# Row maxima of the attention scores from 32-row strips, four heads at once

## The chip, the cores and the metric

One core of one Trainium2 chip (trn2) runs the whole kernel. The metric is the device time of one launch in microseconds (us). Times are the median of several runs; they are not the profile's span, which is a little shorter.

## The reference

Input x has 16 batches of 512 tokens with 128 features. Four layers follow each other, each added to its input after a layer norm: attention with a relative position bias ("aa"), a mixture of 8 experts (top 2), attention without bias ("ab"), the experts again. What the change touches is the attention, 16 heads of 8 dimensions:

```python
q = shape(hidden_states @ Wq + bq)      # (B, 16 heads, S, 8)
k = shape(hidden_states @ Wk + bk)
v = shape(hidden_states @ Wv + bv)
scores = jnp.einsum('bhqd,bhkd->bhqk', q * scale, k)
scores = scores + position_bias * 8.0    # first attention only
attn = jax.nn.softmax(scores, axis=-1)
ctx_out = jnp.einsum('bhqk,bhkd->bhqd', attn, v)
return ctx_out @ Wo + bo
```

## The kernel before, in words

The program is `attention_phase` (aa), `ffn_phase`, `attention_phase` (ab), `ffn_phase`. Only `attention_phase` and its helper `setup_bias` (aa only) change.

**Precision by parts.** q and k are fp32. Each is split into three bf16 parts (high, middle, last), and a product of q and k is the sum of nine bf16 products. For each head the parts lie one under the other in a stack: `q_stack` and `k_stack` hold 72 rows of products (9 x 8 dimensions), 12 rows of the constant part of the bias (zero rows in ab), zero rows up to 96, and three rows with the negative row maximum in three bf16 parts against rows of ones. One matmul over 99 rows (L518) thus gives score minus row maximum for 128 keys x 512 queries, and ScalarE's exponential (L589) reads it from PSUM. In aa GpSimd multiplies the band near the diagonal by its bias factors (L625, L627).

**Stages.** A batch goes through four stages, and one step of the loop works on four batches at once: "front" for batch s+2 (normalize, transpose x, project q, k, v, split q and k, store the parts to DRAM), "A" for batch s+1 (row maxima), "B" for batch s (scores, exponentials, value products), "tail" for batch s-1 (last heads, output projection, residual). Steps run from -2 to 16; the loop is unrolled by two.

**Slots.** A step has 16 slots, one for each head in A and B. In a slot TensorE (the last `step` of the tensor block, L499 to L527) issues for c = 0 to 3: a maxima matmul of A (L510: 96 rows, 128 queries x 512 keys, into bank c of the four banks of `a_ps`), a score matmul of B (L518, into one of the two banks of `b_ps`), and once in the slot the value products (`value_products`, L494): four fp32 matmuls of 9 columns each, in four column strips of the array, for one quarter of the keys of the group of four heads before. They stand behind c = 1, in slots 0, 4, 8 and 12 behind c = 3. Before c = 0 and c = 2 the A matmuls wait until VectorE has taken the maxima of the same pair of banks of the slot before (`max_taken`); a B matmul waits until ScalarE has read the bank two scores back (`exp_done`). VectorE's `reduce_max` (L750) takes one pair of banks at a time, two in a slot.

**The spare bank.** All other results of TensorE go through one PSUM bank, `spare`. An order written out by hand says at the end of which slot it is used, and at which slot and pair (VectorE) or tile (ScalarE) it is read:

```python
SPARE_USES = [
    (1, "xT", "front"), (2, "max_hi", "B"), (3, "q", "front"), (4, "heads2", "tail"), (5, "k", "front"),
    (6, "heads3", "tail"), (7, "v", "front"), (8, "outT", "tail"), (9, "max_lo", "A"), (10, "y", "tail"),
    (12, "heads0", "B"), (14, "heads1", "B"),
]
```

A use waits until the use before has been read (`use_spare`, L426, waits for `spare_free`). ScalarE reads xT at (2, 1), q at (4, 1), k at (6, 1), outT at (9, 1). VectorE reads in pieces: of max_hi piece 1 at (3, 0) frees the bank, of heads2 piece 1 at (5, 0), of heads3 piece 1 at (7, 0), v at (7, 1), of max_lo piece 1 at (10, 0), of y piece 0 at (11, 1), of heads0 and heads1 piece 1 at (13, 0) and (15, 0). Each piece stands behind the `reduce_max` of its slot and pair on VectorE's queue. The neighbours: L659 (max piece 1), L700 (heads piece 1), L675 (v), L684 (copy of the values), L727 (copy of mean and variance). ScalarE copies the finished heads (L573) at the start of slots 0, 4, 8, 12.

**DMAs.** SP issues them in a fixed order (`step` of the sync block): the parts are stored to DRAM (L409), a wait, then the stacks are loaded by halves of eight heads, each half as three DMAs for k (L385) and nine for q (L388), and the maxima are put into their three rows (L394). Both stacks exist twice; batch s+1's halves are loaded while batch s's are read.

## Time and profile before

| what | value |
|---|---|
| median of 3 runs | 3073.25 us (3068.41 to 3075.96) |
| profiled execution, its span (the page gives no other time of it) | 3065.2 us |
| TensorE (PE) busy | 2544.0 us, 83% |
| VectorE (DVE) busy | 1969.0 us, 64% |
| ScalarE (ACT) busy | 1729.2 us, 56% |
| GpSimd (POOL) busy | 1144.2 us, 37% |
| DMA | 205.59 MB, mean 67 GB/s |

The page lists one execution. A busy share is an average over phases with different limits, so for a change in the attention the views that count are the busy times in a window of one step, and the timeline, where each row has start, duration, engine, line, operands, and in brackets how long the engine was idle before and what released it. PE is TensorE's matmuls, PEld its weight loads, SPq the queue that issues DMAs.

### The profile page before, as it was taken

What the parts mean: (1) busy time and instruction counts of PE and PEld (TensorE: products, weight loads), DVE (VectorE), ACT (ScalarE), POOL (GpSimd) and SP (SyncE); (2) the same over time, 40 slices, a digit from 0 to 9 for tenths busy, and PEclk for the clock granted to TensorE, in tenths of its full rate; (3) what the DMA queues carried; (4) which work ended last, traced back from release to release, by engine and by line L of the source; (5) the groups of instructions that cost most, each with busy time, mean ns of one, the idle gap of its engine ahead of it and who ended that gap; (6) DMA issues with size and microseconds to landing.
All of it is one profiled execution on the core that took longest, in us unless ns stands there. A gap on an engine that the chain in (4) does not pass through costs nothing. (4 is left out here: it accounts for less than half of the span.)

```text
span 3065.2 us, 56977 instructions
## 1 busy us (share of the span) xinstructions
PE 2544.0 (83%) x15144; PEld 1266.7 (41%) x15145; DVE 1969.0 (64%) x3815; ACT 1729.2 (56%) x3979; POOL 1144.2 (37%) x1180
## 2 busy tenths in 40 slices
PE   1499999999999865899806999999999997499983
PEld 0123223323333254888701333333333324488872
DVE  3588788888798453233376887787788864432244
ACT  0167667667677623565502767777667774165651
POOL 2156556556555527470751100100001000665246
PEclk9899999999999967999956999999999997599996
DMA  7221111221121022231313121221221202133234
GB/s 188 74 58 61 51 58 47 63 58 47 54 57 53 2 74 81 88 110 57 100 35 83 56 63 51 61 60 48 65 58 49 63 17 62 56 103 96 76 85 116
DMA packets 251546, 205.59 MB, mean 67 GB/s; under 512 B 45200, under 2 KB 230640, under 8 KB 251376
## 3 DMA queue, kind: packets, MB, share of 16 engines
q1 hardware_dynamic: 235008, 170.35, 19.8%
q0 software_dynamic: 16384, 33.59, 3.5%
q14 instruction: 106, 0.87, 0.1%
q8 instruction: 48, 0.79, 0.1%
HBM read 128.23 MB, written 73.62 MB: 66 GB/s over the span
## 5 line engine op out<-in xcount | busy, mean ns | idle before, releaser
L750 DVE TENSOR_REDUCE ab_row_max<-ab_a_ps 128x2 f32<-128x1024 f32 x512 | 619.6, 1218 | 170.8 <-PE ab_a_ps L510 165.9
L589 ACT ACTIVATE aa_probs<-aa_b_ps 128x512 f32<-128x512 f32 x1024 | 558.2, 598 | 301.5 <-PE aa_b_ps L518 298.6
L750 DVE TENSOR_REDUCE aa_row_max<-aa_a_ps 128x2 f32<-128x1024 f32 x512 | 616.5, 1214 | 135.8 <-PE aa_a_ps L510 115.1
L589 ACT ACTIVATE ab_probs<-ab_b_ps 128x512 f32<-128x512 f32 x1024 | 557.9, 598 | 258.3 <-PE ab_b_ps L518 255.4
L625 POOL TENSOR_TENSOR aa_probs<-aa_probs,aa_band 128x576 f32<-128x576 f32 x256 | 360.3, 1407 | 404.8 <-ACT aa_probs L589 404.6
L1293 ACT ACTIVATE f_hiddenT<-f_up_ps,f_small_cols 128x128 f32<-128x128 f32 x1192 | 340.9, 368 | 226.5 <-PE f_down_ps L1248 214.1
L510 PE MATMUL aa_a_ps<-aa_k_stack,aa_q_stack 96*128 96x512 bf16 x1024 | 403.9, 401 | 54.0 <-DVE aa_row_max L750 39.0
L518 PE MATMUL ab_b_ps<-ab_q_stack,ab_k_stack 99*128 99x512 bf16 x1024 | 394.6, 388 | 32.9 <-ACT ab_probs L589 28.6
L510 PE MATMUL ab_a_ps<-ab_k_stack,ab_q_stack 96*128 96x512 bf16 x1024 | 399.6, 397 | 23.9 <-DMA ab_q_stack<-ab_parts_q 14.3
L518 PE MATMUL aa_b_ps<-aa_q_stack,aa_k_stack 99*128 99x512 bf16 x1024 | 396.7, 390 | 17.6 <-ACT aa_probs L589 13.4
L1239 PE MATMUL f_up_ps<-f_xsT,f_w_now 128*128 128x128 f32 x2384 | 339.2, 287 | 25.3 <-DVE f_w_now L1439 22.9
L1168 POOL DMA_INDIRECT f_row_space<-results_dram,f_slot_of x256 | 245.9, 961 | 301.3 <-DMA results_dram<-f_ys 224.8
L1239 PEld LDWEIGHTS f_up_ps<-f_xsT,f_w_now 128*128 128x128 f32 x2384 | 301.0, 198 | 43.9 <-issue 28.6
L1248 PE MATMUL f_down_ps<-f_w,f_hiddenT 128*128 x2384 | 315.2, 276 | 3.6 <-ACT f_hiddenT L1293 3.6
L1150 POOL DMA_INDIRECT sorted_dram<-f_row_space,f_slot_of x256 | 251.4, 982 | 147.5 <-issue 77.4
L1248 PEld LDWEIGHTS f_down_ps<-f_w,f_hiddenT 128*128 128x128 f32 x2384 | 290.2, 192 | 4.7 <-issue 4.7
L1445 DVE TENSOR_TENSOR f_ys<-f_down_ps,f_b_rows 128x128 f32<-128x128 f32 x298 | 86.3, 290 | 311.1 <-PE f_down_ps L1248 310.5
L494 PE MATMUL aa_o_ps<-aa_probs,aa_v_aug 128*9 128x512 f32 x2048 | 275.5, 612 | 6.4 <-POOL aa_probs L627 4.1
L494 PE MATMUL ab_o_ps<-ab_probs,ab_v_aug 128*9 128x512 f32 x2048 | 273.6, 608 | 1.5 <-ACT ab_heads_raw L573 1.5
L1439 DVE COPY f_w_now<-f_w 128x512 f32 x298 | 133.2, 449 | 196.2 <-issue 98.3
L604 POOL TENSOR_TENSOR ab_rest<-ab_proj,ab_q_parts 128x512 f32<-128x512 f32 x16 | 18.5, 1157 | 632.5 <-ACT ab_q_parts L538 632.5
L510 PEld LDWEIGHTS aa_a_ps<-aa_k_stack,aa_q_stack 96*128 96x128 bf16 x1024 | 100.1, 100 | 322.8 <-issue 143.1
(235 smaller groups left out, 2450.3 us busy)
## 6 DMA issues: line engine op xcount, KB each, us to landing
f_xs<-sorted_dram SPq DMA_DIRECT2D x298, 64.0 KB
results_dram<-f_ys SPq DMA_DIRECT2D x298, 64.0 KB
aa_k_stack<-aa_parts_k SPq DMA_DIRECT2D x96, 192.0 KB
aa_q_stack<-aa_parts_q SPq DMA_DIRECT2D x288, 64.0 KB
ab_k_stack<-ab_parts_k SPq DMA_DIRECT2D x96, 192.0 KB
ab_q_stack<-ab_parts_q SPq DMA_DIRECT2D x288, 64.0 KB
f_w<-in_L_ffn_w SPq DMA_DIRECT2D x32, 256.0 KB, 6.1
aa_parts_q<-aa_q_parts SPq DMA_DIRECT2D x16, 384.0 KB, 2.3
```

The source lines that it names most:

```text
L494: last = nc.tensor.matmul(o_ps[32 * j:32 * j + V_COLS, :], v_aug[which][:, c, h, :], probs[:, h % (2 * GROUP), c, :], start=(c == 0), stop ...
L510: last = nc.tensor.matmul(a_ps[:, c, :], q_stack[1 - par][0:A_ROWS, slot, c * P:(c + 1) * P], k_stack[1 - par][0:A_ROWS, slot, :], start=T ...
L518: nc.tensor.matmul(b_ps[:, c % 2, :], k_stack[par][0:B_ROWS, slot, c * P:(c + 1) * P], q_stack[par][0:B_ROWS, slot, :], start=True, stop=T ...
L589: nc.scalar.activation(probs[:, slot % (2 * GROUP), c, :], b_ps[:, c % 2, :], ACT.Exp).then_inc(exp_done, 1)
L625: nc.gpsimd.tensor_tensor(first, first, table, ALU.mult)
L750: nc.vector.reduce_max(row_max[:, TILES * slot + 2 * i:TILES * slot + 2 * i + 2], a_ps[:, 2 * i:2 * i + 2, :], AX.X).then_inc(max_taken, 1)
L1150: nc.gpsimd.indirect_dma_start(out=xs_dram[c % 2], in_=x_norm[:, CHUNK_START[c] + t, :], in_offset=None, out_offset=bass.IndirectOffsetOnA ...
L1168: nc.gpsimd.indirect_dma_start(out=result(c, i, t), out_offset=None, in_=ys_dram[c % 2], in_offset=bass.IndirectOffsetOnAxis(ap=slots(c, i ...
L1239: last = nc.tensor.matmul(up_ps[:, parity, span], w1_now[:, parity, span], xsT[:, parity, :], start=True, stop=True)
L1248: last = nc.tensor.matmul(down_ps[:, parity, 0:EMBD], hiddenT[:, parity, f * P:(f + 1) * P], w2_sb[:, bass.ds(e, 1), f, :].rearrange("p o ...
L1293: last = nc.scalar.activation(hiddenT[:, parity, span], up_ps[:, parity, span], ACT.Relu, bias=b1_cols[:, bass.ds(e, 1), f])
L1439: nc.vector.tensor_copy(w1_now[:, parity, :], w1_sb[:, bass.ds(e, 1), :].rearrange("p o n -> p (o n)")).then_inc(w1_ready, 1)
```

## The change

The row maxima (A) are no longer computed from the 96-row stacks. They get strips of their own: for head 4g + j, rows 32j to 32j + 24 of `q_strip` and `k_strip` hold three bf16 products (high x high, high x middle, middle x high), in aa with four more rows for the constant bias; four heads lie side by side in the 128 rows. A slot computes, for four heads and one quarter of the queries, four matmuls of 24 (aa: 28) rows in four row strips of the array, into the four banks of `a_ps`; they all stand behind the slot's four scores and value products, ahead of the slot's use of the spare bank. The scores (B) keep the 99-row stacks. These exist once instead of twice, and each half is loaded when the scores of that half of the batch before are done. To load q's rows in three DMAs instead of nine, q's parts are stored three times to DRAM; the strips' terms are stored too. The strips exist twice. The tables of the spare bank, of VectorE's and of ScalarE's pieces do not change.

```diff
@@ SP: what a step loads and stores
                 def load_stacks(which, h):
...
                     for i in range(PARTS):
+                        rows = slice(i * PARTS * HEAD_DIM, (i + 1) * PARTS * HEAD_DIM)
+                        q_rows = q_dram[which][i].rearrange("(h d) j n -> (d j) h n", d=HEAD_DIM)
+                        sp.dma_start(k_stack[rows, heads, :], k_rows[:, heads, :]).then_inc(stack_loaded[h], 16)
+                        sp.dma_start(q_stack[rows, heads, :], q_rows[:, heads, :]).then_inc(stack_loaded[h], 16)
+
+                def load_strips(which):
+
+                    for j in range(GROUP):
+                        rows = slice(STRIP * j, STRIP * j + STRIP_ROWS)
+                        for strip, drams in ((q_strip, strip_dram[0]), (k_strip, strip_dram[1])):
+                            src = drams[which].rearrange("(g j d) t n -> j (d t) g n", j=GROUP, d=HEAD_DIM)
+                            sp.dma_start(strip[which][rows, :, :], src[j]).then_inc(strip_loaded, 16)
+
+                def store_parts(which):
+
+                    q_parts, q_terms = parts[0], strip_dram[0][which]
+                    for j in range(PARTS):
+                        dst = q_dram[which].rearrange("i e j n -> e i j n")[:, :, j, :]
+                        sp.dma_start(dst, q_parts[:]).then_inc(parts_stored, 16)
+                    twice = [P, 2, SEQ]
+                    sp.dma_start(q_terms[:, 0:2, :], q_parts[:, 0:1, :].broadcast_to(twice)).then_inc(parts_stored, 16)
+                    sp.dma_start(q_terms[:, 2:3, :], q_parts[:, 1:2, :]).then_inc(parts_stored, 16)
+
+                def store_k_parts(which):
+                    k_parts, k_terms = parts[1], strip_dram[1][which]
+                    twice = [P, 2, SEQ]
+                    sp.dma_start(k_dram[which], k_parts[:]).then_inc(parts_stored, 16)
+                    sp.dma_start(k_terms[:, 0:3:2, :], k_parts[:, 0:1, :].broadcast_to(twice)).then_inc(parts_stored, 16)
+                    sp.dma_start(k_terms[:, 1:2, :], k_parts[:, 1:2, :]).then_inc(parts_stored, 16)
...
                 def step(st, par, on):
+                    if on("B"):
+
+                        wait(sp, b_full, st.at(lambda s: HEADS * TILES * s))
+                        load_stacks(par, 1)
+                        store_max(1, st.at(lambda s: 6 * s + 6))
+                        wait_apart(sp, stack_loaded[1], st.at(lambda s: 16 * per_half * (s + 1)), passed)
                     if on("A"):
 
-                        wait(sp, b_full, st.at(lambda s: HEADS * TILES * s))
-                        load_stacks(1 - par, 1)
+                        wait(sp, b_full, st.at(lambda s: HEADS * TILES * s + half * TILES))
+                        load_stacks(1 - par, 0)
+                    if on("front"):
+                        sp.wait_ge(parts_ready, st.at(lambda s: 2 * (s + 2) + 1))
+                        store_parts(par)
+                        sp.wait_ge(parts_ready, st.at(lambda s: 2 * (s + 2) + 2))
+                        store_k_parts(par)
+                        wait_apart(sp, parts_stored, st.at(lambda s: 16 * per_store * (s + 3)), passed)
+
+                        wait(sp, a_full, st.at(lambda s: PAIRS * (s + 1)))
+                        load_strips(par)
...
@@ TensorE
+                def maxima_scores(st, par, slot):
+
+                    g, c = slot // TILES, slot % TILES
+                    for j in range(GROUP):
+                        if j % 2 == 0:
+                            wait(pe, max_taken, st.at(lambda s: PAIRS * (s + 1) + 2 * slot + j // 2 - 1))
+                        rows = slice(STRIP * j, STRIP * j + strip_rows)
+                        last = nc.tensor.matmul(a_ps[:, j, :], q_strip[1 - par][rows, g, c * P:(c + 1) * P],
+                                                k_strip[1 - par][rows, g, :], start=True, stop=True)
+                        if j % 2 == 1:
+                            last.then_inc(a_full, 1)
...
                         for c in range(TILES):
-                            if on("A"):
-                                if c % 2 == 0:
-
-                                    wait(pe, max_taken, st.at(lambda s: PAIRS * (s + 1) + 2 * slot + c // 2 - 1))
-                                last = nc.tensor.matmul(a_ps[:, c, :],
-                                                        q_stack[1 - par][0:A_ROWS, slot, c * P:(c + 1) * P],
-                                                        k_stack[1 - par][0:A_ROWS, slot, :], start=True, stop=True)
-                                if c % 2 == 1:
-                                    last.then_inc(a_full, 1)
                             if on("B"):
...
                             if c == (TILES - 1 if slot % GROUP == 0 else 1):
                                 value_products(st, par, on, slot)
+                        if on("A"):
+                            maxima_scores(st, par, slot)
                         for at, what, stage in SPARE_USES:
...
@@ VectorE
-                                nc.vector.reduce_max(row_max[:, TILES * slot + 2 * i:TILES * slot + 2 * i + 2],
+                                g, c = slot // TILES, slot % TILES
+                                by_head = row_max[:].rearrange("p (h t) -> p h t", t=TILES)
+                                nc.vector.reduce_max(by_head[:, GROUP * g + 2 * i:GROUP * g + 2 * i + 2, c],
                                                      a_ps[:, 2 * i:2 * i + 2, :], AX.X).then_inc(max_taken, 1)
```

In the setup the second stack is no longer cleared (in ab one `memset` less on VectorE, L326, and one less on GpSimd; in aa two less on GpSimd), VectorE writes the one set of rows of ones that is left, and in aa the constant rows are loaded into one stack (four DMAs) and into eight strip regions of each strip pair (sixteen DMAs) instead of into two stacks (eight DMAs).

## Rows read from the trace of the kernel before

**Rows 1.** The page, busy time by engine.

```profile
PE 2544.0 (83%) x15144; PEld 1266.7 (41%) x15145; DVE 1969.0 (64%) x3815; ACT 1729.2 (56%) x3979; POOL 1144.2 (37%) x1180
```

**Rows 2.** Windows: length; busy PE, PEld, DVE, ACT, POOL; granted clock; DMA share, GB/s.

```profile
621.47:677.58 56.11, 54.06 (x303) 18.11 (x302) 50.03 (x69) 40.28 (x77) 33.60 (x36) 1.00 0.20 57
...
2122.22:2176.70 54.48, 53.85 (x303) 18.07 (x302) 45.35 (x69) 40.29 (x78) 4.64 (x4) 1.00 0.20 59
2176.70:2235.54 58.84, 55.48 (x303) 18.20 (x302) 45.53 (x69) 40.49 (x77) 4.64 (x4) 0.97 0.18 55
```

**Rows 3.** Groups by line: busy us, mean ns, then idle before and releasers.

```profile
L750 DVE TENSOR_REDUCE ab_row_max<-ab_a_ps 128x2 f32<-128x1024 f32 x512 | 619.6, 1218 | 170.8 <-PE ab_a_ps L510 165.9 <-DVE mv_all L727 2.9
...
L589 ACT ACTIVATE ab_probs<-ab_b_ps 128x512 f32<-128x512 f32 x1024 | 557.9, 598 | 258.3 <-PE ab_b_ps L518 255.4
...
L684 DVE COPY aa_v_aug<-aa_v_stage 128x576 f32<-128x576 f32 x16 | 20.3, 1268 | 0.0
```

**Rows 4.** Timeline of TensorE in that ab step: start, duration, line, operands.

```profile
2126.09 0.38 PE L510 MATMUL ab_a_ps<-ab_k_stack,ab_q_stack 96*128 96x512 bf16 x1
2126.30 0.38 PE L518 MATMUL ab_b_ps<-ab_q_stack,ab_k_stack 99*128 99x512 bf16 x1
2126.61 1.05 PE L494 MATMUL ab_o_ps<-ab_probs,ab_v_aug 128*9 128x512 f32 x8
2127.59 0.39 PE L510 MATMUL ab_a_ps<-ab_k_stack,ab_q_stack 96*128 96x512 bf16 x1
...
2128.48 0.60 PE L432 MATMUL ab_spare<-ident,ab_x_norm 128*128 128x128 f32 x4
2128.91 0.38 PE L510 MATMUL ab_a_ps<-ab_k_stack,ab_q_stack 96*128 96x512 bf16 x1
...
2134.82 1.02 PE L458 MATMUL ab_spare<-ab_x_normT,ab_w 128*128 128x512 f32 x2
2135.68 0.38 PE L510 MATMUL ab_a_ps<-ab_k_stack,ab_q_stack 96*128 96x512 bf16 x1
```

**Rows 5.** Timeline of a score and its exponential, then behind the loop's branch.

```profile
2125.86 0.38 PE L518 MATMUL ab_b_ps<-ab_q_stack,ab_k_stack 99*128 99x512 bf16 x1
...
2126.28 1.09 ACT L589 ACTIVATE ab_probs<-ab_b_ps 128x512 f32<-128x512 f32 x2 [0.92 <-PE ab_b_ps L518]
...
2179.92 0.59 ACT L573 COPY ab_heads_raw<-ab_o_ps 128x512 f32<-128x512 f32 x1 [2.63 <-issue]
...
2180.40 2.17 ACT L589 ACTIVATE ab_probs<-ab_b_ps 128x512 f32<-128x512 f32 x4
...
2181.06 0.39 PE L518 MATMUL ab_b_ps<-ab_q_stack,ab_k_stack 99*128 99x512 bf16 x1 [2.96 <-ACT ab_probs L589]
```

**Rows 6.** Timeline of slot 3: VectorE's maxima, the piece of max_hi.

```profile
2134.19 0.27 DVE L659 SCALAR_TENSOR_TENSOR ab_max_rest<-ab_spare,ab_max_parts 32x128 f32<-32x128 f32 x1
2134.39 0.38 PE L510 MATMUL ab_a_ps<-ab_k_stack,ab_q_stack 96*128 96x512 bf16 x1
...
2134.80 1.23 DVE L750 TENSOR_REDUCE ab_row_max<-ab_a_ps 128x2 f32<-128x1024 f32 x1 [0.35 <-PE ab_a_ps L510]
...
2135.94 0.20 DVE L663 CAST ab_max_parts<-ab_max_rest 32x128 bf16<-32x128 f32 x1
```

**Rows 7.** Groups by line: weight loads of ab, 9 and 128 columns.

```profile
L510 PEld LDWEIGHTS ab_a_ps<-ab_k_stack,ab_q_stack 96*128 96x128 bf16 x1024 | 99.5, 99 | 288.0 <-issue 164.6 <-DVE ab_row_max L750 56.0 <-DMA ab_q_stack<-ab_parts_q 14.6
...
L494 PEld LDWEIGHTS ab_o_ps<-ab_probs,ab_v_aug 128*9 128x9 f32 x2048 | 30.8, 88 | 90.1 <-issue 87.2 <-ACT ab_probs L589 2.9
```

**Rows 8.** Timeline of SP: half a stack's twelve loads, then the maxima's store.

```profile
656.60 0.31 SPq L385 DMA_DIRECT2D aa_k_stack<-aa_parts_k  x1
...
664.66 1.85 SPq L394 DMA_DIRECT2D aa_q_stack<-aa_max_parts  x3
```

**Rows 9.** Timeline of VectorE in ab's setup.

```profile
1596.62 3.47 DVE L326 MEMSET ab_q_stack<- 32x4096 f32 x1 [0.80 <-issue]
```

**Rows 10.** Busy times of a maxima-only stretch of ab.

```profile
1660.00:1674.00 14.00, 11.85 (x24) 1.66 (x25) 14.00 (x16) 0.00 (x0) 0.00 (x0) 0.50 0.44 112
```

More of the change, by code:

```diff
@@ L25 @@
 MAX_ROW = 96
-A_ROWS = MAX_ROW
 B_ROWS = MAX_ROW + PARTS
+STRIP = 32
+STRIP_TERMS = 3
+STRIP_ROWS = STRIP_TERMS * HEAD_DIM
 BAND = P + MAX_DISTANCE
@@ L377, in load_stacks @@
                 def load_stacks(which, h):
+                    heads = slice(h * half, (h + 1) * half)
+                    k_rows = k_dram[which].rearrange("(h d) j n -> (d j) h n", d=HEAD_DIM)
                     for i in range(PARTS):
-                        row = i * PARTS * HEAD_DIM
-                        rows = slice(row, row + PARTS * HEAD_DIM)
-                        heads = slice(h * half, (h + 1) * half)
-                        k_rows = parts_dram[1].rearrange("(h d) j n -> (d j) h n", d=HEAD_DIM)
@@ L384, in load_stacks @@
-                        q_rows = parts_dram[0].rearrange("(h d) j n -> d j h n", d=HEAD_DIM)
-                        sp.dma_start(k_stack[which][rows, heads, :], k_rows[:, heads, :]).then_inc(stack_loaded[h], 16)
-                        for j in range(PARTS):
-                            dst = q_stack[which][row + j:row + j + PARTS * (HEAD_DIM - 1) + 1:PARTS, heads, :]
-                            sp.dma_start(dst, q_rows[:, i, heads, :]).then_inc(stack_loaded[h], 16)
-                def store_max(which, h, count):
+                        rows = slice(i * PARTS * HEAD_DIM, (i + 1) * PARTS * HEAD_DIM)
@@ L404, in step @@
                     if on("A"):
-                        wait_apart(sp, stack_loaded[1], st.at(lambda s: 16 * per_half * (s + 2)), passed)
+                        store_max(0, st.at(lambda s: 6 * (s + 1) + 3))
+                        wait_apart(sp, stack_loaded[0], st.at(lambda s: 16 * per_half * (s + 2)), passed)
                     if on("front"):
-                        for i in range(2):
-                            sp.wait_ge(parts_ready, st.at(lambda s: 2 * (s + 2) + i + 1))
-                            sp.dma_start(parts_dram[i], parts[i][:]).then_inc(parts_stored, 16)
@@ L410, in step @@
-                        wait_apart(sp, parts_stored, st.at(lambda s: 32 * (s + 3)), passed)
-                        wait(sp, b_full, st.at(lambda s: HEADS * TILES * s + half * TILES))
-                        load_stacks(par, 0)
-                    if on("A"):
-                        store_max(1 - par, 0, st.at(lambda s: 6 * (s + 1) + 3))
-                    if on("front"):
-                        wait_apart(sp, stack_loaded[0], st.at(lambda s: 16 * per_half * (s + 3)), passed)
+                        wait_apart(sp, strip_loaded, st.at(lambda s: 16 * per_strip * (s + 3)), passed)
@@ L822, in _ @@
                 sp.wait_ge(const_stored, 16)
-                sp.wait_ge(stacks_filled, 2)
-                sp.wait_ge(q_filled, 2)
+                sp.wait_ge(stacks_filled, 1)
+                sp.wait_ge(q_filled, 1)
                 sp.wait_ge(tiles_marked, 2)
-                for which in range(2):
-                    sp.dma_start(q_stack[which][CONST_ROW:CONST_ROW + PARTS * TILES, :, :],
-                                 const_dram.rearrange("h r q -> r h q")).then_inc(rows_loaded, 16)
-                    for i in range(PARTS):
-                        row = CONST_ROW + i * TILES
-                        heads = tile_is.rearrange("p (o q) -> p o q", o=1).broadcast_to([TILES, HEADS, SEQ])
-                        sp.dma_start(k_stack[which][row:row + TILES, :, :], heads).then_inc(rows_loaded, 16)
@@ L833, in _ @@
-                sp.wait_ge(rows_loaded, 16 * 2 * (1 + PARTS))
+                every = tile_is.rearrange("p (o q) -> p o q", o=1)
+                sp.dma_start(q_stack[CONST_ROW:CONST_ROW + PARTS * TILES, :, :],
+                             const_dram.rearrange("h r q -> r h q")).then_inc(rows_loaded, 16)
+                for i in range(PARTS):
+                    row = CONST_ROW + i * TILES
+                    sp.dma_start(k_stack[row:row + TILES, :, :],
+                                 every.broadcast_to([TILES, HEADS, SEQ])).then_inc(rows_loaded, 16)
@@ new lines, in _ @@
+                firsts = const_dram.rearrange("(g j) r q -> j r g q", j=GROUP)
+                for which in range(2):
+                    for j in range(GROUP):
+                        rows = slice(STRIP * j + STRIP_ROWS, STRIP * j + STRIP_ROWS + TILES)
+                        sp.dma_start(q_strip[which][rows, :, :], firsts[j, 0:TILES]).then_inc(rows_loaded, 16)
+                        sp.dma_start(k_strip[which][rows, :, :],
+                                     every.broadcast_to([TILES, GROUPS, SEQ])).then_inc(rows_loaded, 16)
@@ L853, in _ @@
                                         pattern=[[-1, SEQ]], channel_multiplier=P).then_inc(tiles_marked, 1)
-                for i in range(2):
-                    nc.gpsimd.memset(words(q_stack[i][64:MAX_ROW]), 0.0).then_inc(q_filled, 1)
+                nc.gpsimd.memset(words(q_stack[64:MAX_ROW]), 0.0).then_inc(q_filled, 1)
             @block.scalar
```

58 lines of the change are left out of this document (32 added, 26 removed).

## Prediction

> **What bounds the kernel now.** The page comes first: TensorE is busy 83% of the span, more than any other engine [rows 1]. The slices show two stretches at nine tenths or more, the two attention phases (aa and ab), and between and behind them the expert phases, which the change does not touch. So I read one steady batch step of each attention phase with the busy times by window, from the last exponential of one batch to that of the next [rows 2]. A step is 54.48 us in ab and 56.11 us in aa; every second one, behind a branch of the loop, is 4 to 5 us longer, which I leave as it is. In ab TensorE is busy 53.85 of 54.48 us, VectorE 45.35, ScalarE 40.29: TensorE bounds it. In aa VectorE has 50.03 of 56.11, as GpSimd works beside it. The groups behind these times are the maxima, 32 a step at 1.22 us, and the exponentials, 64 a step at 0.60 us [rows 3].
>
> The order on TensorE is in the timeline [rows 4]. A bf16 matmul follows another after 0.21 to 0.22 us. Behind a score matmul the value products begin after 0.31 (0.09 for turning from the whole array to column strips), and after their start the next matmul begins 0.98 later. Four fp32 transposes take 0.43, a projection 0.86. A slot now is eight bf16 matmuls and the value products, 8 x 0.22 + 0.09 + 0.98 = 2.83, plus its use of the spare bank.
>
> **The change, part by part.** Four maxima matmuls of a slot become four strips in four banks, behind the slot's score matmuls. *The block.* If strips overlap as the four column strips of the value products do, it costs 0.22; if one waits for the other, 4 x 0.22, some 0.87. Between them decides the weight load: a load of 128 bf16 columns lasts 99 ns, one of 9 columns 88 ns [rows 7], so most of it is a fixed delay and loads can follow each other closely. I take 0.30, near the lower end, plus 0.10 to turn the array back; the turn into it costs 0.09, as it does now. The Trainium skill, "TensorE: Matmul & The Clock Gate", in its part on packing small matmuls, gives 3.07 times for four row strips of 512 columns; 0.87 / 3.07 would be 0.28 and the sum some 8 us lower. No row here shows row strips.
>
> *TensorE's own work* for a slot: two scores 0.22 + 0.31, value products 0.98, two scores 0.22 + 0.31, block and turn 0.40: 2.44. A step has 16, 39.0 us, and six sets of transposes at 0.43, four projections (q, k, v, y) at 0.86 and 0.2 for two small transposes: 6.2. Together 45.2. That alone would be a gain of 9 us a step, and it does not arrive, for three reasons.
>
> *Waits on ScalarE.* The maxima matmuls no longer fill the time between scores. A score starts, its exponential starts 0.42 later [rows 5]; exponentials follow after 0.54 (four in 2.17), and a score two further starts 0.06 after the end of the older exponential (2180.40 + 0.60 to 2181.06). In twelve slots the value products cover this. In slots 0, 4, 8 and 12 they stand behind all four scores: scores start at 0, 0.22, 1.06 and 1.60, value products at 1.91, the block at 2.89 instead of 2.04. Four times 0.85 is 3.4: 48.6. The copy of the heads (0.59 [rows 5]) opens the same slots; ahead of slots 0 and 12, where no use of the spare bank gives ScalarE time, it pushes the first exponential and all behind it by 0.75: 1.5, to 50.1. The other ScalarE pieces (x transposed, q, k and their high and middle parts, output transposed) push the next slot by 0.2 to 0.6 in five slots: 1.7, to 51.8. The last two terms come from a chain that I wrote out slot by slot.
>
> *The hand-over of the spare bank* is the dearest term. The table of uses stays as it is: q ends slot 3, k slot 5, v slot 7, y slot 10, and each waits until the use before it is free. VectorE frees it in pieces (3, 0), (5, 0), (7, 0) and (10, 0): behind the first maximum of the same slot. Now the first maxima pair of a slot is computed at its start, 2.8 us ahead of the use, and the wait is covered: in the timeline q starts 0.43, two matmuls, behind the slot's last maxima matmul (2134.39 to 2134.82 [rows 4, 6]). In the changed kernel the pair is computed right ahead of the use. Its second strip starts about 0.04 behind the block's start, the maximum 0.41 after that (2134.39 to 2134.80), the piece behind it 1.14 later and takes 0.27 [rows 6], the release 0.06: 1.92 from the block's start, where TensorE would be free after 0.40. So TensorE stands for 1.52, four times a step: 6.1, to **57.9** us in ab against 54.48. The other uses (slots 1, 2, 4, 6, 8, 9, 12, 14) are freed by ScalarE or a slot earlier and find the bank free. VectorE's 45.35 fit into 57.9. In aa copying v takes 1.27 us [rows 3], just ahead of slot 7, and delays v's hand-over by 0.6: 58.5 against 56.11.
>
> *Sum over steps.* Thirteen steps of each phase hold every stage: ab 13 x 3.4 = 45, aa 13 x 2.4 = 31. The first batch step lacks the stage of the batch before (one stall instead of four): +0.5 each. The last with maxima lacks the front (one stall): about -2.9 each. The last step has no maxima: nothing. The step ahead of the first scores, maxima alone, is bound by VectorE (14.00 of 14.00 us busy [rows 10]); the block now comes in later behind the projections: +2.5 each. Sum +76.
>
> *Setup.* ab clears one q stack less on VectorE, which everything there waits for: 3.47 + 0.80 = 4.3 us less [rows 9]. In aa sixteen small DMAs replace the second set of four large ones ahead of the phase: twelve issues more at 0.31 to 0.67 [rows 8] are +4 to +8, and the large set's transfer that goes is a gain of about that size, an estimate; taken as 0, kept as plus or minus 8.
>
> *DMAs.* A step would issue 34 instead of 32 from SP, of 5.4 instead of 3.1 MB. Half a stack (twelve DMAs, 1152 KB) takes 8.06 us of issue [rows 8], 143 KB/us; an issue there takes 0.31 (the first) to 0.67 (the mean), so six need two to four. The stores of q and k (2304 KB), a wait for them, eight strip loads (768 KB) and the store of the maxima queue behind each other from slot 8 on. k's last part is ready some 34 us into the step, so the strips are loaded at about 47 and the maxima stored at 51, before the next step begins at 57.9. Cost 0, covered by the second half of the step. Without that cover it would be the lateness itself, third rival. Half 1, loaded at the step's start into the single stack, is needed at slot 8, some 31 us later: covered.
>
> Together 76 - 4 = +72. The profiled execution's span is 3065.2 us, 8 below the median of 3073.25 of the runs; 3065.2 + 72 + 8 = **3145**.
>
> **Rivals.** *1. Faster: the bank's hand-overs stay covered, and VectorE becomes the bound.* Then ab stands at the 51.8 from above (-2.7), aa at slots in which VectorE's share exceeds TensorE's, some 54.5 (-1.6); with -6 at the ends and -4 of setup that is -66: 3007. For it: TensorE's own 45.2 us would lie below VectorE's 45.35 and 50.03. Against it: the order of reduce and piece in slots 3, 5, 7, 10. It decides if q starts within 0.5 us of the block's end. The Trainium skill, "TensorEngine Tiling (Array Packing)", in its section on the PSUM bottleneck, says that emptying PSUM can become the bound once tiling speeds TensorE up; that is this rival. Chance 0.11.
> *2. The strips run one after the other* (the change does not do what it says): 0.57 more a block, 9.1 a step, 30 steps: 3145 + 273 = 3418. Chance 0.04.
> *3. The strip loads are late.* At 143 KB/us the 4.2 MB from slot 8 on take 29.5 us and land some 60 us into the step; 3 us more in 26 steps: 3223. Chance 0.06.
> *4. TensorE's clock falls to 1.2 GHz in the stalls*, as it stood in the maxima-only stretch, granted 0.50, where TensorE waits for VectorE between pairs [rows 10]; 1.5 us more at each of 104 stalls: 3301. Against it: in the steady ab step the grant is 1.00 though TensorE already waits here and there [rows 2]. Chance 0.05.
> *5. Stalls and savings cancel:* if two of the four stalls were half covered and the block cost 0.22, a step is as long as now: 3073. Chance 0.06.
>
> **How the numbers follow.** The forecast has 0.68. Its own bounds: a block of 0.22 gives -33, of 0.40 +42; the terms from the written-out chain are good to 1 us a step, 26 us. The range 3068 to 3240 holds the forecast with these, rival 3 (3223) and rival 5 (3073); outside lie rivals 1, 2 and 4, together 0.20. A measurement of this kernel tells about 0.3%, 9 us, from no change. Faster 0.11 (rival 1), same 0.06 (rival 5), slower 0.83 (the rest).
>
> **What would show it.** Right: an ab step near 58 us and an aa step near 58.5; q, k, v, y each starting 1.9 us behind the first strip of their slot, with VectorE's piece as releaser; TensorE's busy time in an ab step near 46; strips starting within 0.1 us of each other; the block 2.9 us behind the slot's first score in slots 4, 8, 12. Wrong: strips 0.2 apart; q, k, v, y close behind the strips; an ab step below 54; waits of TensorE on strip or maxima stores.

## The result and the profile after

The changed kernel takes 3276.06 us (median of 4 runs, 3255.49 to 3285.64) against 3074.22 us: ratio 1.0667, 95% interval 1.0631 to 1.0703. It is slower, as forecast, but by 202 us instead of 72, outside the range. The profiled executions differ by 218.7 us (span 3283.9 against 3065.2).

The page of the changed kernel, busy times, granted clock by slice, and groups:

```profile
PE 2505.0 (76%) x15144; PEld 1181.5 (36%) x15145; DVE 1900.7 (58%) x3814; ACT 1723.7 (52%) x3979; POOL 1132.9 (34%) x1175
...
PEclk9999889888898975999955998989898999589997
...
L797 DVE TENSOR_REDUCE ab_row_max<-ab_a_ps 128x2 f32<-128x1024 f32 x512 | 614.1, 1216 | 287.6 <-PE ab_a_ps L545 286.8
...
L634 ACT ACTIVATE ab_probs<-ab_b_ps 128x512 f32<-128x512 f32 x1024 | 558.1, 599 | 369.9 <-PE ab_b_ps L561 368.4
```

No engine got more work [rows 1, 3], and the busy shares fell: VectorE's idle time ahead of its maxima rose from 170.8 to 287.6 us, ScalarE's ahead of its exponentials from 258.3 to 369.9. What was lost is waiting. The steps show it; windows as in [rows 2], from the last exponential of one batch to that of the next (length; busy PE, PEld, DVE, ACT, POOL; granted clock; DMA share, GB/s), two of aa, two of ab:

```profile
276.69:336.60 59.91, 49.26 (x304) 14.49 (x302) 46.08 (x69) 40.08 (x78) 33.85 (x36) 1.00 0.38 94
473.43:545.30 71.87, 54.32 (x303) 15.33 (x302) 46.16 (x69) 40.27 (x77) 33.82 (x36) 0.88 0.33 78
2290.33:2353.34 63.01, 53.67 (x304) 16.10 (x302) 44.83 (x70) 40.08 (x78) 4.90 (x4) 0.92 0.37 88
2612.57:2672.86 60.29, 50.34 (x304) 14.89 (x302) 44.69 (x70) 40.00 (x78) 4.77 (x4) 0.97 0.39 93
```

In none of these four is an engine busy for nine tenths. The first row is the one full step of aa with the clock at full all the way: 59.91 against 56.11. In ab no full step is without low clock; the last row is the shortest. The second row, behind the loop's branch, has a granted clock of 0.88; as the clock stands either at 2.4 or at 1.2 GHz, that is 71.87 x 0.12 x 2 = 17 us at the low level. So worked out for each of the 13 full steps (those that hold every stage) of a phase, and averaged:

| kernel, us | aa step | of it at low clock | ab step | of it at low clock |
|---|---|---|---|---|
| before | 58.48 | 3.2 | 56.33 | 1.6 |
| changed | 67.21 | 13.7 | 64.11 | 11.3 |

The differences, 8.73 and 7.78, times 13 are 214.6 of the 218.7 us. The expert phases are as they were.

In the kernel before, the clock falls ten times in these 26 steps, each time at the loop's branch, in or behind a wait of TensorE of 2.9 to 3.9 us. One of them, before: TensorE all but idle, and 0.89 us later at low clock with TensorE busy throughout:

```profile
2178.09:2181.06 2.97, 0.01 (x2) 0.01 (x1) 2.25 (x5) 1.14 (x3) 0.00 (x0) 1.00 0.41 124
2181.95:2185.36 3.41, 3.41 (x12) 0.47 (x11) 1.16 (x2) 1.22 (x3) 0.00 (x0) 0.50 0.52 128
```

In the changed kernel it falls 66 times, and more than half of these falls lie in steps that are not behind the branch, where no wait of TensorE lasts longer than 1.50 us.

What the forecast called its dearest term stands in the timeline of slot 3 of an ab step (columns as in [rows 4]):

```profile
2370.52 0.40 PE L545 MATMUL ab_a_ps<-ab_k_strip,ab_q_strip 24*128 24x512 bf16 x4
...
2370.95 1.23 DVE L797 TENSOR_REDUCE ab_row_max<-ab_a_ps 128x2 f32<-128x1024 f32 x1 [0.32 <-PE ab_a_ps L545]
...
2372.09 0.27 DVE L704 SCALAR_TENSOR_TENSOR ab_max_rest<-ab_spare,ab_max_parts 32x128 f32<-32x128 f32 x1
...
2372.42 1.18 PE L497 MATMUL ab_spare<-ab_x_normT,ab_w 128*128 128x512 f32 x2 [1.50 <-DVE ab_max_rest L704]
```

Four strips together last 0.40, hardly more than one matmul of [rows 4]: they overlap. The first pair of maxima starts 0.43 behind the start of the block, the piece of max_hi stands behind it on VectorE's queue, and the projection of q starts 1.90 behind the block's start after 1.50 of idling. Before, q started 0.43 behind the slot's last maxima matmul [rows 4, 6]. The waits of TensorE by releaser (us in total, times, longest) name the same pieces:

```profile
PE aa_spare L513 <- DVE aa_max_rest L704: 21.0, 14, 1.5
PE ab_spare L513 <- DVE ab_max_rest L704: 21.0, 14, 1.5
PE aa_spare L497 <- DVE aa_max_rest L704: 20.9, 14, 1.5
PE ab_spare L497 <- DVE ab_max_rest L704: 20.3, 14, 1.5
PE aa_spare L497 <- DVE aa_heads_out L745: 16.8, 13, 1.4
PE ab_spare L494 <- DVE ab_heads_out L745: 15.7, 13, 1.3
PE ab_spare L497 <- DVE ab_heads_out L745: 14.9, 13, 1.5
PE ab_a_ps L545 <- DMA ab_k_strip<-ab_k_strip_dram: 13.9, 1, 13.9
PE aa_spare L494 <- DVE aa_heads_out L745: 13.5, 13, 1.0
```

The eight rows of the spare bank add up to 144 us. They do not show the whole delay of v in aa, as TensorE there waits within the block first, for VectorE's second pair of maxima:

```profile
306.27 0.39 PE L545 MATMUL aa_a_ps<-aa_k_strip,aa_q_strip 28*128 28x512 bf16 x2
307.38 0.39 PE L545 MATMUL aa_a_ps<-aa_k_strip,aa_q_strip 28*128 28x512 bf16 x2 [0.72 <-DVE aa_row_max L797]
308.81 0.94 PE L494 MATMUL aa_spare<-aa_w,aa_x_normT 128*128 128x128 f32 x6 [1.04 <-DVE aa_heads_out L745]
```

From the block's start to v are 2.54 us; in the same step it is 1.89 to 1.91 for q, k and y. TensorE waits for the strips once in a phase, ahead of the first maxima, and never in a steady step.

What the forecast did not have is seen in slots 0 and 1 of a step:

```profile
2161.74 1.90 PE L533 MATMUL ab_o_ps<-ab_probs,ab_v_aug 128*9 128x512 f32 x8
...
2165.08 1.05 PE L533 MATMUL ab_o_ps<-ab_probs,ab_v_aug 128*9 128x512 f32 x8
```

The same eight value products last 1.90 in the first slot and 1.05 in the next: the first stand at 1.2 GHz (granted 0.50 from 2161.74 to 2163.50).

### The profile page after: what moved, and what is told of

Read it like the earlier page. It is cut to its first block and busy times, and to the rows that moved or that the text cites. A ratio compares the mean times of both kernels' runs of the same rounds, so it can differ in the third digit from the quotient of the medians.

```text
span 3283.9 us, 57128 instructions
## 1 busy us (share of the span) xinstructions
PE 2505.0 (76%) x15144; PEld 1181.5 (36%) x15145; DVE 1900.7 (58%) x3814; ACT 1723.7 (52%) x3979; POOL 1132.9 (34%) x1175
## 5 line engine op out<-in xcount | busy, mean ns | idle before, releaser
L797 DVE TENSOR_REDUCE ab_row_max<-ab_a_ps 128x2 f32<-128x1024 f32 x512 | 614.1, 1216 | 287.6 <-PE ab_a_ps L545 286.8
L634 ACT ACTIVATE ab_probs<-ab_b_ps 128x512 f32<-128x512 f32 x1024 | 558.1, 599 | 369.9 <-PE ab_b_ps L561 368.4
L561 PE MATMUL ab_b_ps<-ab_q_stack,ab_k_stack 99*128 99x512 bf16 x1024 | 357.4, 413 | 64.9 <-ACT ab_probs L634 51.1
L561 PE MATMUL aa_b_ps<-aa_q_stack,aa_k_stack 99*128 99x512 bf16 x1024 | 358.0, 414 | 52.4 <-ACT aa_probs L634 38.0
L533 PE MATMUL aa_o_ps<-aa_probs,aa_v_aug 128*9 128x512 f32 x2048 | 300.2, 662 | 5.9 <-POOL aa_probs L672 4.8
L533 PE MATMUL ab_o_ps<-ab_probs,ab_v_aug 128*9 128x512 f32 x2048 | 298.5, 659 | 1.5 <-ACT ab_heads_raw L618 1.5
L561 PEld LDWEIGHTS ab_b_ps<-ab_q_stack,ab_k_stack 99*128 99x128 bf16 x1024 | 92.2, 100 | 364.3 <-ACT ab_probs L634 324.3
L561 PEld LDWEIGHTS aa_b_ps<-aa_q_stack,aa_k_stack 99*128 99x128 bf16 x1024 | 92.8, 101 | 350.1 <-ACT aa_probs L634 306.5
L545 PE MATMUL aa_a_ps<-aa_k_strip,aa_q_strip 28*128 28x512 bf16 x1024 | 147.0, 428 | 90.2 <-DVE aa_row_max L797 75.7
```

The lines of the kernel that those rows point to most:

```text
L533: last = nc.tensor.matmul(o_ps[32 * j:32 * j + V_COLS, :], v_aug[which][:, c, h, :], probs[:, h % (2 * GROUP), c, :], start=(c == 0), stop ...
L545: last = nc.tensor.matmul(a_ps[:, j, :], q_strip[1 - par][rows, g, c * P:(c + 1) * P], k_strip[1 - par][rows, g, :], start=True, stop=True)
L561: nc.tensor.matmul(b_ps[:, c % 2, :], k_stack[0:B_ROWS, slot, c * P:(c + 1) * P], q_stack[0:B_ROWS, slot, :], start=True, stop=True).then_ ...
L634: nc.scalar.activation(probs[:, slot % (2 * GROUP), c, :], b_ps[:, c % 2, :], ACT.Exp).then_inc(exp_done, 1)
L797: nc.vector.reduce_max(by_head[:, GROUP * g + 2 * i:GROUP * g + 2 * i + 2, c], a_ps[:, 2 * i:2 * i + 2, :], AX.X).then_inc(max_taken, 1)
```

## The experiments

Two things were to be told apart: the place of the maxima block in the slot (hand-overs and ScalarE's pace) and the strips themselves (their time, their turns of the array, the clock). Times are medians; the ratio is against the kernel before, run on the same chip.

### The order alone: e4_whole_late

The kernel before, its 96-row maxima matmuls unchanged but gathered behind the slot's scores. No strips.

```diff
                         for c in range(TILES):
-                            if on("A"):
...
                             if on("B"):
...
+                        for c in range(TILES):
+                            if on("A"):
+                                if c % 2 == 0:
+                                    wait(pe, max_taken, ...)
+                                last = nc.tensor.matmul(a_ps[:, c, :], ...)
```

> The kernel before, with its four 96-row maxima matmuls of a slot moved behind the slot's scores and value products, ahead of the use of the spare bank; double stacks, loads and tables as before the change. It is the order of the change without strips. Theory (order makes the loss): q, k, v, y wait 1.2 us each (release 2.10 behind the first matmul, TensorE free at 0.87), slots 0, 4, 8, 12 wait for ScalarE as in the changed kernel, a step is 62 to 64 us at full clock, 3270 to 3330 us, and low-clock stretches appear as in the changed kernel if stalls make them. Rival (strips of 24 or 28 rows make the clock fall): the same waits, but a granted clock near 0.97 in the attention steps. Rival (strips, stores and single stacks make the loss): within 30 us of the kernel before.

Measured: 3264.60, ratio 1.0627 (1.0599 to 1.0656), nearly the whole loss without a single strip. Timeline of a slot and the window of one step, as in [rows 2], in this kernel:

```profile
2239.43 1.03 PE L521 MATMUL ab_a_ps<-ab_k_stack,ab_q_stack 96*128 96x512 bf16 x4
...
2241.54 1.12 PE L458 MATMUL ab_spare<-ab_x_normT,ab_w 128*128 128x512 f32 x2 [1.08 <-DVE ab_heads_out L701]
```

```profile
2407.17:2469.24 62.07, 54.31 (x304) 18.49 (x304) 45.76 (x69) 40.19 (x77) 4.64 (x4) 1.00 0.18 52
```

The hand-over wait is there, 1.08 instead of 1.50, as four whole matmuls keep TensorE busy for longer than four strips. The low clock is hardly more than before: 2.9 us a step in aa and 2.6 in ab. So the order makes the stalls, and stalls of 1.08 between whole matmuls do not bring the clock down; whether stalls of 1.50 between them would, no run shows. Its steps at full clock are 62.2 (aa) and 61.8 to 62.1 (ab); with strips they are 59.9 and, as an estimate, 59.0 (60.29 less the price of 3.4 us at low clock, worked out below as 0.37 each). The strips do save 2 to 3 us a step there, and the clock takes it back.

### Only the hand-overs: e1_pieces

```diff
-    ... (3, 0, "max_hi.1", "B"), ... (5, 0, "heads2.1", "tail"), ... (7, 0, "heads3.1", "tail"), ... (10, 0, "max_lo.1", "A"),
+    ... (2, 1, "max_hi.1", "B"), ... (4, 1, "heads2.1", "tail"), ... (6, 1, "heads3.1", "tail"), ... (9, 1, "max_lo.1", "A"),
```

The four pieces that free the bank are read half a slot earlier, ahead of the slot's first maximum; the rest is the changed kernel.

> The changed kernel with four pieces of VectorE moved half a slot ahead: max_hi piece 1 from (3, 0) to (2, 1), heads2 from (5, 0) to (4, 1), heads3 from (7, 0) to (6, 1), max_lo from (10, 0) to (9, 1). TensorE's order, the strips and the DMAs stay. Theory (four hand-overs of 1.5 us a step, and a clock that falls mostly because TensorE stands there): the waits of q, k, v, y on VectorE fall from 1.5 to under 0.3 us, a step becomes 5 to 6 us shorter and the low-clock stretches mostly go as well, 3040 to 3070 us. Rival (the clock falls because short strips and waits on ScalarE leave TensorE too little work, stalls or not): waits gone, low-clock stretches stay as many or grow, 3110 to 3140 us. Rival (single stacks or late loads): no more than 20 us gained, about 3260 us.

Measured: 3067.74, ratio 0.9976 (0.9961 to 0.9991). This alone takes back 208 us. TensorE's waits in this kernel:

```profile
PE aa_a_ps L545 <- DVE aa_row_max L797: 76.5, 68, 5.9
...
PE ab_b_ps L561 <- ACT ab_probs L634: 52.9, 81, 3.5
...
PE ab_a_ps L545 <- DVE ab_row_max L797: 30.4, 50, 1.8
```

The eight rows of the spare bank are gone. A step with the clock at full all the way, one of aa and one of ab:

```profile
924.53:979.67 55.14, 49.34 (x303) 14.80 (x302) 46.48 (x69) 40.10 (x78) 33.92 (x36) 1.00 0.42 102
1900.71:1954.63 53.92, 49.21 (x304) 14.48 (x302) 44.99 (x70) 40.08 (x77) 4.91 (x4) 1.00 0.43 103
```

That is 59.9 to 55.1 in aa and about 59.0 to 53.9 in ab, by 4.8 and 5.1 and not by 6.1. One possible reason, not tried, is that the stalls had also given ScalarE time to catch up. The time at low clock falls to 5.3 (aa) and 3.4 (ab), the strips being the same. That is still more than the 3.2 and 1.6 before the change: steps of aa that are not behind the branch have 3.4 us each, where the kernel before has none. So the strips bring some low clock by themselves, and most of it only with the stalls beside them.

### Where the block stands: e2_early, e3_mid, e6_mix, e7_early_later

e2_early has the block at the start of the slot:

```diff
+                        if on("A"):
+                            maxima_scores(st, par, slot)
                         for c in range(TILES):
...
-                        if on("A"):
-                            maxima_scores(st, par, slot)
```

> The changed kernel with the block of four strips moved from the end of the slot to its start, ahead of the slot's scores; tables, strips and DMAs stay. The first maxima pair is then ready some 2.5 us ahead of the use of the spare bank, as before the change. Theory (hand-overs, and a clock that falls with them): like the moved pieces, 3040 to 3070 us. Rival (clock falls for want of work): 3110 to 3140 us. Rival (loads): about 3260 us, with TensorE waiting for strips at slot 0.

e3_mid has it behind the second score, ahead of the value products:

```diff
+                            if on("A") and c == 1:
+                                maxima_scores(st, par, slot)
```

> The changed kernel with the block of four strips behind the slot's second score: in twelve slots straight ahead of the value products, in slots 0, 4, 8, 12 in the wait of the third score for ScalarE. Theory: hand-overs cost under 0.5 us each, one turn of the array less in twelve slots (1 us a step), the block free in the other four (1.6 us a step): 2 to 3 us a step shorter than with the block at the start, 2980 to 3040 us. Rival (clock falls for want of work): 3070 to 3120 us.

e6_mix is e2_early with e3_mid's place in slots 0, 4, 8 and 12:

```diff
+                        if on("A") and slot % GROUP:
+                            maxima_scores(st, par, slot)
...
+                            if on("A") and c == 1 and slot % GROUP == 0:
+                                maxima_scores(st, par, slot)
```

> The version with the block at the slot's start, but in slots 0, 4, 8 and 12 the block stands behind the second score, where TensorE waits for ScalarE anyhow. If the wait of the third and fourth score on ScalarE costs the 0.85 us of the forecast and the block fits into it, 4 x 0.3 us a step less: 3005 to 3025 us. Rival (VectorE, waiting longer for its maxima in these slots, takes it back): 3035 to 3065 us.

e7_early_later is e2_early with VectorE's first pieces of max_hi, heads2, heads3, max_lo, heads0 and heads1 half a slot later:

```diff
-    ... (2, 1, "max_hi.0", "B"), (3, 0, "max_hi.1", "B"), ...
+    ... (3, 0, "max_hi.0", "B"), (3, 0, "max_hi.1", "B"), ...
```

> The version with the block at the slot's start, and VectorE's first pieces of max_hi, heads2, heads3, max_lo, heads0, heads1 moved half a slot later, next to their second pieces. In the version with the block at the start VectorE waits 130 us in all for TensorE's transposes of the heads ahead of these pieces. If those waits lie on the path (aa, where VectorE is busy 50 of 55 us), 1 to 2 us a step of aa go: 3010 to 3030 us. Rival (VectorE's waits are only moved; TensorE is the bound): 3035 to 3050 us.

| kernel | us | ratio (95%) | mean step aa, ab | at low clock aa, ab |
|---|---|---|---|---|
| e2_early | 3043.20 | 0.9903 (0.9874 to 0.9932) | 58.61, 54.28 | 7.4, 3.2 |
| e3_mid | 3062.79 | 0.9966 (0.9951 to 0.9981) | 59.17, 55.54 | 4.5, 3.9 |
| e6_mix | 3048.34 | 0.9916 (0.9888 to 0.9944) | 59.34, 54.60 | 8.9, 4.2 |
| e7_early_later | 3049.64 | 0.9918 (0.9890 to 0.9947) | 58.56, 54.50 | 6.3, 3.2 |

e2_early beats both kernels. Timeline of its slot 3, and its shortest ab step:

```profile
1736.60 0.65 PE L545 MATMUL ab_a_ps<-ab_k_strip,ab_q_strip 24*128 24x512 bf16 x4
...
1738.17 0.27 DVE L704 SCALAR_TENSOR_TENSOR ab_max_rest<-ab_spare,ab_max_parts 32x128 f32<-32x128 f32 x1
...
1738.77 0.60 PE L563 MATMUL ab_b_ps<-ab_q_stack,ab_k_stack 99*128 99x512 bf16 x2
...
1739.21 1.02 PE L497 MATMUL ab_spare<-ab_x_normT,ab_w 128*128 128x512 f32 x2
```

```profile
1728.66:1780.58 51.92, 48.88 (x303) 14.58 (x302) 45.03 (x69) 40.27 (x77) 4.65 (x4) 1.00 0.45 108
```

The block comes 2.61 ahead of q, VectorE's piece ends 0.77 before q, which follows the scores after 0.44 and waits for nothing. The step is 51.92 against 54.48. e3_mid was expected at 2980 to 3040 and missed: its full-clock ab step is 53.20, not shorter than 51.92, and why was not followed up. e6_mix and e7_early_later gain nothing on e2_early; their rivals held. None of these four has the stalls of 1.50, and their low clock is still 4.5 to 8.9 us in aa and 3.2 to 4.2 in ab, above the kernel before.

In aa e2_early gains nothing (58.61 against 58.48). There TensorE waits for VectorE's maxima, longest behind the loop's branch; this row of its waits stood at 39.0 us in all, at most 3.9, in the kernel before:

```profile
PE aa_a_ps L545 <- DVE aa_row_max L797: 77.3, 80, 7.0
```

### The block's time, and the loads: e5_twice, e9_loads

e5_twice computes every block of the changed kernel twice into the same banks, with the semaphore on the second.

```diff
+                    for again in range(2):
...
-                        if j % 2 == 0:
+                            if j % 2 == 0 and not again:
```

> The changed kernel with each block of four strips computed twice in a row, the result taken from the second: 0.22 us more work a slot, 3.5 us a step, and the hand-overs wait as before. At a constant clock: 92 us more than the changed kernel, some 3370 us. Theory A (the clock falls because TensorE has too little to do, strips being short): low-clock time in the thirteen full steps goes down from 11 to 14 us a step to under 7, which gives back 1 to 3 us a step, 3290 to 3340 us. Theory B (row strips as such, with few rows in use, keep the clock down): as much low-clock time as before or more, 3350 to 3400 us.

Measured: 3389.36, ratio 1.1022 (1.0981 to 1.1062), theory B. In this kernel:

```profile
2398.91 0.61 PE L546 MATMUL ab_a_ps<-ab_k_strip,ab_q_strip 24*128 24x512 bf16 x8
2399.45 0.66 PE L471 MATMUL ab_spare<-ident,ab_heads_raw 128*128 128x128 f32 x4
```

The second block adds 0.22: from the first strip to the next matmul 0.54, against 0.32 for one block. (Where the third strip has to wait for VectorE it takes longer, 0.76 at 2368.41 to 2369.17.) 512 blocks x 0.22 are 113 us, and 113 arrive. The waits for the spare bank stay, 143.8 us in all against 144.1. The low clock stays about as it was, 11.6 us a step in aa and 12.3 in ab against 13.7 and 11.3, so it does not follow the number of strips, and more work of this kind for TensorE does not lift it.

e9_loads is the kernel before with the changed kernel's loads of the scores' stacks: q's parts stored three times, six DMAs per half instead of twelve.

```diff
-                        for j in range(PARTS):
-                            dst = q_stack[which][row + j:row + j + PARTS * (HEAD_DIM - 1) + 1:PARTS, heads, :]
-                            sp.dma_start(dst, q_rows[:, i, heads, :]).then_inc(stack_loaded[h], 16)
+                        sp.dma_start(q_stack[which][rows, heads, :], q_rows[:, heads, :]).then_inc(stack_loaded[h], 16)
```

> The kernel before with one part of the change alone: q's parts stored three times to DRAM, each half of the stacks loaded with six DMAs instead of twelve; both stacks still exist twice, no strips, order of TensorE unchanged. Every theory that I still hold expects no effect: same steps, 3060 to 3085 us, no wait of TensorE on a load. If loads or their contention had a share in the loss, it would show as 20 us or more above the kernel before.

Measured: 3077.49, ratio 1.0026 (1.0009 to 1.0043). These loads have no share that matters. The single stacks and the strips' own stores and loads are not in this kernel; they are in e1_pieces and e2_early, which are no slower than the kernel before.

### The clock: e8_inplace, e10_rows64, e11_rows72

e8_inplace spreads the changed kernel's strips, one ahead of each score, where the 96-row matmuls stood, so that each is alone and turns the array twice.

```diff
                         for c in range(TILES):
+                            if on("A"):
+                                maxima_scores(st, par, slot, c)
```

> The changed kernel with the four strips of a slot spread out, each where a whole maxima matmul stood before the change (ahead of the c-th score), so that none overlaps another and each turns the array there and back. Work: 4 x (0.22 + 0.19) = 1.64 us a slot instead of 0.87 before and 0.32 as a block. If turning costs what the value products' rows showed, the step is 9 to 12 us longer than before the change, 3300 to 3390 us. Rival (a single strip costs no turn, the wait for ScalarE hides it): 3060 to 3150 us; this would mean that overlap of strips is not what the block gains by.

Measured: 3955.11 (3918.76 and 3991.47; these two runs alone, so no interval), far above the expectation. The profile is of the longer one. Timeline, then a window of 158 us, of this kernel:

```profile
2700.91 0.39 PE L544 MATMUL ab_a_ps<-ab_k_strip,ab_q_strip 24*128 24x512 bf16 x1
2701.22 0.39 PE L562 MATMUL ab_b_ps<-ab_q_stack,ab_k_stack 99*128 99x512 bf16 x1
2701.55 0.38 PE L544 MATMUL ab_a_ps<-ab_k_strip,ab_q_strip 24*128 24x512 bf16 x1
```

```profile
2602.00:2760.00 158.00, 154.80 (x602) 40.63 (x601) 92.87 (x136) 86.81 (x152) 9.27 (x8) 0.78 0.30 71
```

Each turn makes a matmul 0.31 to 0.33 from its neighbour instead of 0.22. The bigger effect is the clock: TensorE is busy 154.80 of 158.00 us and is granted 0.78; of a step's mean of 90 us in aa and 85 in ab, 59 and 48 are at low clock.

e10_rows64 is the kernel before with its maxima in place, from 64 of the 96 rows; e11_rows72 from 72. e10_rows64 leaves out the last eight rows of products and, in aa, the bias constants from the maximum; e11_rows72 the bias constants only.

```diff
-A_ROWS = MAX_ROW
+A_ROWS = 64
```

> The kernel before, maxima matmuls in place, with only the first 64 of their 96 rows (it leaves out the last third of the products and the bias constants of the maximum). If a matmul of up to 64 rows turns the array, each score and maxima matmul starts 0.31 to 0.32 us behind the other instead of 0.22, eight times a slot, a step of about 64 us or more. Theory (turns make the clock fall, however many rows): low-clock time of 20 us or more a step as with the spread strips, and over 3500 us in all. Rival (few rows make it fall): turned, but with low-clock time under 10 us a step, 3300 to 3400 us. If nothing turns: as before, 3070 us.

> The same with 72 rows (it leaves out the bias constants of the maximum and the zero rows), where the array should not turn: scores and maxima 0.22 us apart, 3060 to 3090 us, low-clock time as in the kernel before (about 3 us a step in aa, 2 in ab). It is the control of the run with 64 rows: fewer rows without turning. If few rows by themselves let the clock fall, it rises here to 4 us a step or more.

Measured: e10_rows64 3451.76, ratio 1.1251 (1.1211 to 1.1291); e11_rows72 3076.09, 1.0035 (1.0019 to 1.0052). At full clock, first two matmuls of e10_rows64, then two of e11_rows72:

```profile
2100.13 0.39 PE L510 MATMUL ab_a_ps<-ab_k_stack,ab_q_stack 64*128 64x512 bf16 x1
2100.45 0.39 PE L518 MATMUL ab_b_ps<-ab_q_stack,ab_k_stack 99*128 99x512 bf16 x1
```

```profile
2195.83 0.39 PE L510 MATMUL ab_a_ps<-ab_k_stack,ab_q_stack 72*128 72x512 bf16 x1
2196.05 0.38 PE L518 MATMUL ab_b_ps<-ab_q_stack,ab_k_stack 99*128 99x512 bf16 x1
```

With 64 rows the turns appear (0.32 from one to the next), with 72 they don't (0.22), and e11_rows72 has as little low clock as the kernel before (2.4 and 1.8 us a step). Two windows of e10_rows64:

```profile
1989.35:2053.07 63.72, 63.59 (x304) 19.06 (x303) 46.19 (x69) 43.39 (x76) 4.63 (x4) 1.00 0.18 51
2060.00:2120.00 60.00, 60.00 (x222) 15.07 (x214) 29.25 (x39) 30.12 (x54) 4.63 (x4) 0.71 0.13 36
```

The result lies between the two theories: its time is close to what the theory of the turns expected, its time at low clock, 10.2 us a step, to the rival's. All its low clock in full steps sits in those behind the loop's branch, up to 41 us in one, and TensorE is busy 60.00 of 60.00 us at 0.71 in the second window: there the clock stays low through continuous work full of turns, for up to 41 us on end; the steps between, with the same work, are at full clock all the way (first window). In the kernel before, without turns between these matmuls, it was back at full after 3.4 to 10.2 us a step. With 24 rows and the same turns (e8_inplace) it is far worse, so the rows count too, or the strips' separate weights; these two were not parted.

## Why the prediction was wrong

**Right, with sizes.** Strips overlap: block and turn took 0.32 in slot 2 of that ab step, forecast 0.40:

```profile
2367.66 0.40 PE L545 MATMUL ab_a_ps<-ab_k_strip,ab_q_strip 24*128 24x512 bf16 x4
2367.98 0.28 PE L484 MATMUL ab_spare<-ident,ab_row_max 128*32 128x128 f32 x1
```

The Trainium skill, "TensorE: Matmul & The Clock Gate", Part 3 on packing small matmuls, gives 3.07 times for four row strips of 512 columns, by which the four strips alone would take an estimated 0.28; without the turn the trace leaves about 0.22, and the second block of e5_twice adds the same 0.22. The hand-overs were as forecast: TensorE stood 1.50 for q, forecast 1.52, and v in aa came later by 0.6. In the full-clock aa step the block came 2.85 behind the first score in slots 4 and 8, forecast 2.9, and 3.48 in slot 12. Strips and stores were not late: rival 3 fell. Rival 2 fell with the overlap.

**Nearly right.** The chain of a full-clock step was somewhat short: 59.9 in aa against 58.5, about 59.0 in ab against 57.9. One sign missed: TensorE's busy time in an ab step was to be near 46 and is 50.34 in the shortest one, and 49.26 in the full-clock aa step. Busy time counts a matmul ahead of a wait in full, 0.38 and not 0.22; how much of the difference that makes was not taken apart.

**The step that failed** is the clock. The text costed every full step at full clock, "every second one, behind a branch of the loop, is 4 to 5 us longer, which I leave as it is", and gave rival 4 (1.2 GHz in the stalls, 3301) 0.05. Per step the time at low clock rose by 10.5 us in aa and 9.7 in ab. The full steps missed by (8.73 - 2.4) x 13 = 82 and (7.78 - 3.4) x 13 = 57, 139 together. A low microsecond in which TensorE works costs half of one, so the clock can be at most 131 of them. As low clock during a wait costs nothing, it is less: aa steps that are not behind the branch last 59.9, 62.5, 63.8 and 64.9 us with 0, 6.8, 10.2 and 13.7 us of low clock, 0.37 for each. At that price, an estimate, the clock is 20.2 x 0.37 x 13 = 97 of the 139. The longer full-clock chain, 1.4 and 1.1 a step, is 32 more. In aa the longest wait behind the branch grew as well, from 3.3 to 3.9 us to 4.1 to 6.0, some 8 us over five such steps. Outside the full steps about 8 us are left for the ends and the setup.

**What the argument against rival 4 overlooked.** It took the granted 1.00 of the steady step as cover, though [rows 2] has 0.97 behind the branch, where the clock already fell. And it looked for the cause in the stalls alone. The runs show 2.6 to 2.9 us of low clock a step with shorter stalls and no strips (e4_whole_late), 3.2 to 8.9 with strips and without the hand-over stalls (e1_pieces, e2_early, e3_mid, e6_mix, e7_early_later), and 11.3 to 13.7 with both, against 1.6 to 3.2 before. Rival 4's mechanism "in the stalls" is thus a part of it, and its time, 3301, is near the measured one in part by luck: it put 1.5 us on each of 104 stalls.

**The covered case** was mis-sized. 51.8 us for a step without hand-over stalls, the base of rival 1 and its 3007, took away 6.1 for them. e1_pieces removes just them and stands at 53.9: about 5.1 of 6.1 come back. That 51.9 is reached (e2_early) needs the block out of the way of the scores as well, and even this kernel is at 3043 and not 3007, as aa stays at 58.6 a step.

**Still open:** what in short strips draws the clock down: turns, few rows, or both. e8_inplace and e10_rows64 have turns in common, e5_twice doubles the strips without doubling the turns and leaves the clock alone; that speaks for the turns and does not prove it. That the steps behind the loop's branch are hit most goes with TensorE's wait there, 2.9 us and more; no run took that wait away. And the stalls of e4_whole_late are shorter than those of the changed kernel, so the share of the strips beside stalls of the same length is not shown.

## What to carry to other kernels

Before work is moved on an in-order engine, list who frees what behind it on the other engines' queues: the bank's hand-over (1.5 us, four times a step) cost more than the strips saved, and one moved entry of VectorE's table per hand-over, or the block at the slot's start, turned 6.7% slower into 0.2% to 1.0% faster. Read the granted clock per step and not per phase, odd and even steps apart, and give a clock that is already under 1.00 in some of them a price of its own. Small matmuls packed into strips belong together in blocks: here 3276 us and less in blocks of four, 3955 one by one.

## What the runs showed of the hardware

- Turning between the whole array and row strips costs 0.10 us each way (0.32 against 0.22), also for 64 rows and not for 72. The Trainium skill, "TensorEngine Tiling (Array Packing)", in its key properties, says that a change of tiling mode drains the array; the trace agrees in so far as each such change has a step, of this size.
- A second block of four strips right behind the first costs 0.22, as much as the first without its turns (e5_twice).
- The clock can fall without a long wait: in the changed kernel's steps that are not behind the branch no wait of TensorE lasts longer than 1.50 us, and 6.8 to 20.5 us of a step are at low clock in all aa steps of this kind but one.
- The profile's busy share does not tell the clock. TensorE was busy 98% to 100% of a window and was granted 0.78 (e8_inplace), 0.71 and 1.00 (e10_rows64). The Trainium skill, "TensorE: Matmul & The Clock Gate", Part 1, ties the clock to how busy the array has been of late; in these windows the busy time of the profile does not show it.
